# A chunked linear-attention and expert-layer kernel: carried state held as 128x32, small array tiles for its products, two copies moved from GpSimd to VectorE

**Trace summary.** The page is one execution under the profiler, slowest core; times in us unless marked ns, Lnnn a source line. Parts: engine busy times, 40 slices in busy tenths (PEclk is TensorE's granted clock), DMA queues, the critical chain, the costliest instruction groups (busy, mean ns, idle before and its releaser), DMA issues.

```text
span 357.1 us, 14243 instructions
## 1 busy us (share of the span) xinstructions
PE 319.6 (90%) x5230; PEld 266.3 (75%) x5230; DVE 267.3 (75%) x581; ACT 221.0 (62%) x474; POOL 244.5 (68%) x292
## 2 busy tenths in 40 slices
PE   0699997799998899999989999999999997999960
PEld 0699665566666667677678999999899996999950
DVE  4993571699998898888807999988777775778730
ACT  1455987566565564555536777656677775777740
POOL 6342172589999889999919999930077775777873
PEclk9999999999999999999969999999999999999996
DMA  8688077224434211221161111111244543454432
GB/s 227 233 292 266 1 190 197 80 62 116 125 110 121 90 48 56 63 75 51 49 217 43 33 29 45 29 29 44 62 65 69 68 62 46 63 74 62 39 31 22
DMA packets 47257, 32.01 MB, mean 90 GB/s; under 512 B 12502, under 2 KB 44886, under 8 KB 46902
## 3 DMA queue, kind: packets, MB, share of 16 engines
q1 hardware_dynamic: 39270, 23.07, 24.1%
q0 software_dynamic: 7504, 7.95, 13.0%
q10 hardware_dynamic: 432, 0.28, 0.3%
HBM read 18.10 MB, written 13.19 MB: 88 GB/s over the span
## 4 chain that ended last, share of the span: by engine, by line
PE 76%; POOL 5%; issue 4%; DMA 3%; ACT 2%; DVE 2%; SPq 1%; POOLq 1%; ACTq 0%; DVEq 0%
PE PS L1043 73%; POOL out L591 3%; POOL small L576 2%; PE PS L1228 1%; PE PS L1087 1%; DMA C<-k_scr 1%; DMA lbc_scr<-C 1%; DMA elb_scr<-C 1%; POOLq L127 1%; POOL rows L579 0%; DMA dR<-lbc_scr 0%; SPq L380 0%; ACT Z L612 0%; DVE F L990 0%; ACT L648 0%
## 5 line engine op out<-in xcount | busy, mean ns | idle before, releaser
L591 POOL DMA_INDIRECT out<-F,ids x44 | 68.3, 1552 | 48.2 <-DVE ids L980 29.6
L1043 PE MATMUL PS<-C 64*32 64x64 f32 (+3 forms) x2816 | 83.5, 265 | 6.4 <-issue 4.3
L1043 PEld LDWEIGHTS PS<-C 64*32 64x32 f32 (+3 forms) x2816 | 57.9, 118 | 30.0 <-issue 15.4
L990 DVE TENSOR_TENSOR F<-F,PS 128x512 f32<-128x512 f32 x76 | 51.5, 685 | 23.7 <-PE PS L1043 11.8
L1043 PE MATMUL PS<-C,W 128*128 128x256 f16 (+1 forms) x534 | 62.3, 273 | 3.3 <-DVE C L984 2.3
L742 ACT ACTIVATE F<-PS 128x512 f32<-128x512 f32 x76 | 45.5, 598 | 25.2 <-PE PS L1043 18.8
L1043 PEld LDWEIGHTS PS<-C,W 128*128 (+1 forms) x534 | 52.0, 99 | 10.5 <-issue 4.3
L996 DVE TENSOR_TENSOR F<-F 128x512 f16<-128x512 f32 x76 | 52.5, 705 | 4.1 <-ACT F L747 1.5
L747 ACT ACTIVATE F<-F 128x512 f16<-128x512 f32 x76 | 47.2, 628 | 12.4 <-DVE F L990 9.6
L687 ACT ACTIVATE C<-PS 128x512 f32<-128x512 f32 x64 | 38.2, 597 | 24.8 <-PE PS L1043 22.1
L1043 PE MATMUL PS<-xh,W 128*128 (+1 forms) x256 | 45.9, 278 | 0.8 <-DVE F L990 0.4
(11 more groups left out here) (135 smaller groups left out, 552.8 us busy)
## 6 DMA issues: line engine op xcount, KB each, us to landing
F<-w SPq DMA_DIRECT2D x8, 512.0 KB
xsort<-C POOLq DMA_DIRECT2D x1, 2860.0 KB, 9.0
C<-xsort SPq DMA_DIRECT2D x22, 130.0 KB
x_sb<-x SPq DMA_DIRECT2D x8, 256.0 KB, 5.5
k_scr<-C SPq DMA_DIRECT2D x8, 256.0 KB, 3.8
C<-k_scr SPq DMA_DIRECT2D x32, 64.0 KB
out<-x_sb SPq DMA_DIRECT2D x16, 128.0 KB, 1.8
C<-elb_scr SPq DMA_DIRECT2D x30, 64.0 KB, 2.1
```

Source lines behind the costliest of these rows:

```text
L591: pool.indirect_dma_start(out, bass.IndirectOffsetOnAxis(ap=ids[:, k:k + 1], axis=0), ysb[:, n % 2, t, :], None, compute_op=ALU.add).then_ ...
L990: dve.tensor_tensor(silu[:, half, :], silu[:, half, :], PS[:, 3 + 4 * half, :], ALU.mult).then_inc(S["f_h"], 1)
L1043: return pe.matmul(out_, lhsT, rhs, start=start, stop=stop)
```

**Old kernel.**

| what | value |
|---|---|
| time, median of 3 | 360.08 us (359.4 to 362.65) |
| profiled execution: its time, its span | 358.95 us, 357.1 us |
| busy share of the span: PE, DVE, POOL, ACT | 90%, 75%, 68%, 62% |
| busy us in 90 to 120 us of the span: PE, DVE, POOL | 27.86, 28.11, 27.76 |
| busy us in 150 to 180 us of the span: PE, DVE, POOL | 28.37, 23.81, 26.57 |
| `low_w` on DVE (L826) in 62 to 120 us | 13 into one tile, mean 910 ns |
| `low_w` on DVE (L826) in 120 to 180 us | 4, means 887 and 941 ns |
| masking of the state product (L949), 32 times | first at 62.2, last at 175.5 us |
| spreading of the queries on POOL (L540), two steps that follow each other | start at 149.02 and 152.47 us |

**Computes.**

```python
def step(S, inputs):                       # one chunk of tokens, all heads
    qb, kb, vb, lb = inputs                # lb: running sum of the log decay
    o_inter = einsum('bhid,bhde->bhie', qb * exp(lb)[..., None], S)
    A = einsum('bhid,bhjd->bhij', qb, kb)
    A = A * exp(where(mask, lb[..., :, None] - lb[..., None, :], -inf))
    o_intra = einsum('bhij,bhjd->bhid', A, vb)
    tot = lb[..., -1]
    kd = kb * exp(tot[..., None, None] - lb[..., None])
    S_new = exp(tot)[..., None, None] * S + einsum('bhjd,bhje->bhde', kd, vb)
    return (S_new, o_inter + o_intra)
```

**Patch.** The state and its masked product become 128x32: each group of four heads (32 partitions) keeps only its own 32 columns. The product of keys and values is made by eight small array tiles (64 rows, 32 columns) in place of two of 128 columns, and the state's product with the queries by eight of 32x32 in place of two of 128x128. The mask `hmask` (a 0/1 table of 16 columns) is dropped for `hsel` (4 columns). VectorE makes the decayed keys and spreads the values, for the next chunk at the end of its step. TensorE makes the second half's exponents ahead of the state product, and the next chunk's first exponents ahead of the attention values; VectorE multiplies the first half's scores ahead of the masking, the second half's after the state's first update; ScalarE takes the first exponential ahead of the copy of chunk n-2's output. The hunks that drop `hmask` from the constants are left out.

```diff
...
--- before.py
+++ after.py
@@ -275,8 +274,8 @@
         xrow = C.take([P, 2, BT, ROW])
         xsh = C.take([P, 2, BW], F16)
         xsl = C.take([P, 2, BW], F16)
-        state = C.take([P, 2, NS, D])
-        um = C.take([P, 2, NS, D])
+        state = C.take([P, 2, NS, QR])
+        um = C.take([P, 2, NS, QR])
 
         def v_of(rows_, b):
 
@@ -528,42 +527,20 @@
                 pool.tensor_tensor(q_dec[:, b, :], qT[:, c * P:(c + 1) * P], elb_now[:, b, :], ALU.mult
                                    ).then_inc(S["pool_qd"], 1)
 
-            def spread_values(n):
-                b, c = n % 2, chunk(n // 2, n % 2)
-                wait(pool, S["pe_av"], n - 1)
-                pool.tensor_copy(v_of(slice(0, P), b), v_sb[:, c, :].rearrange("p (q h e) -> p q h e", q=HQ, h=HQ)
-                                 ).then_inc(S["pool_v"], 1)
-
             def spread_queries(n):
                 b, c = n % 2, chunk(n // 2, n % 2)
                 wait(pool, S["pe_a"], n - 1)
                 pool.tensor_tensor(qblk[:, b], qT[:, c * P:(c + 1) * P].unsqueeze(1).broadcast_to([P, HQ, P]),
                                    cc("hsel").unsqueeze(2).broadcast_to([P, HQ, P]), ALU.mult).then_inc(S["pool_qb"], 1)
 
-            def decayed_keys(n):
-                b, c = n % 2, chunk(n // 2, n % 2)
-                wait(pool, S["pe_u"], n - 1)
-                pool.tensor_tensor(kd[:, b, :].rearrange("p (h d) -> p h d", d=HD),
-                                   k2[:, c, :].rearrange("p (h d) -> p h d", d=HD),
-                                   sdec[:, c, :].unsqueeze(2).broadcast_to([P, H, HD]), ALU.mult
-                                   ).then_inc(S["pool_kd"], 1)
-
             for n in range(2):
                 pool.wait_ge(S["drained"], piece_of(n * NGRP // 2, 2) + 1)
                 spread_queries(n)
-                spread_values(n)
-            pool.wait_ge(S["sdec"], 1)
-            for n in range(2):
-                decayed_keys(n)
             grown_queries(0)
             scatter(0)
             pool.wait_ge(S["drained"], NPIECE)
             for n in range(2, NCH):
-                if n == 3:
-                    pool.wait_ge(S["late_v"], NGRP - NEARLY)
                 spread_queries(n)
-                decayed_keys(n)
-                spread_values(n)
                 grown_queries(n - 1)
                 scatter(n - 1)
             grown_queries(NCH - 1)
@@ -686,13 +663,13 @@
                         wait(act, S["dve_p"], 2 * n + half - 1)
                         act.activation(ebuf[:, half, :], PS[:, 0, :], ACT.Exp).then_inc(S["act_e"], 1)
 
+                    if has(0):
+                        decays(0)
                     if has(2):
                         act.wait_ge(S["pe_av"], n - 1)
                         wait(act, S["pe_w"], n - 3)
                         act.activation(oT[:, b, :].rearrange("p (s i) -> p s i", s=NS), PS[:, 5:7, 0:SUB], ACT.Copy
                                        ).then_inc(S["act_ot"], 1)
-                    if has(0):
-                        decays(0)
                     if known and n == 0:
                         act.wait_ge(S["grow_ps"], 1)
                         act.activation(elb_now.rearrange("p b t -> p (b t)"), PS[:, 7, 0:2 * P], ACT.Exp
@@ -920,6 +897,27 @@
                 dve.tensor_scalar(v_sb[:, g * GRP:(g + 1) * GRP, :].rearrange("p c d -> p (c d)"),
                                   PS[:, late_bank(g), :], 1.0 / WS, None, ALU.mult).then_inc(S["late_v"], 1)
 
+            def spread_values(n):
+                b, c = n % 2, chunk(n // 2, n % 2)
+                wait(dve, S["pe_av"], n - 1)
+                dve.tensor_copy(v_of(slice(0, P), b), v_sb[:, c, :].rearrange("p (q h e) -> p q h e", q=HQ, h=HQ)
+                                ).then_inc(S["dve_v"], 1)
+
+            def decayed_keys(n):
+                b, c = n % 2, chunk(n // 2, n % 2)
+                wait(dve, S["pe_u"], n - 1)
+                dve.tensor_tensor(kd[:, b, :].rearrange("p (h d) -> p h d", d=HD),
+                                  k2[:, c, :].rearrange("p (h d) -> p h d", d=HD),
+                                  sdec[:, c, :].unsqueeze(2).broadcast_to([P, H, HD]), ALU.mult
+                                  ).then_inc(S["dve_kd"], 1)
+
+            dve.wait_ge(S["blocks_zero"], 1)
+            dve.wait_ge(S["drained"], NEARLY)
+            for n in range(2):
+                spread_values(n)
+            dve.wait_ge(S["drained"], piece_of(NGRP // 2, 2) + 1)
+            dve.wait_ge(S["sdec"], 1)
+            decayed_keys(0)
             late_values(NEARLY)
 
             dve.wait_ge(S["gates"], 2)
@@ -944,23 +942,25 @@
 
                     if has(0):
                         low_w(n)
-                        dve.wait_ge(S["pe_u"], n + 1)
-                        wait(dve, S["dve_s0"], n - 1)
-                        dve.tensor_tensor(um[:, b].rearrange("p s (h e) -> p s h e", e=HD),
-                                          PS[:, 5:7, P:2 * P].rearrange("p s (h e) -> p s h e", e=HD),
-                                          cc("hmask").unsqueeze(1).unsqueeze(3).broadcast_to([P, NS, H, HD]),
-                                          ALU.mult).then_inc(S["dve_um"], 1)
                         if n == 0:
                             for v in range(4):
                                 dve.wait_ge(S[f"k_out{v}"], 16 * (NGRP // 4))
                         scores(0)
-                        scores(1)
+                        dve.wait_ge(S["pe_u"], n + 1)
+                        wait(dve, S["dve_s0"], n - 1)
+                        dve.tensor_tensor(um[:, b].rearrange("p s (k e) -> p s k e", e=HD),
+                                          PS[:, 5:5 + NS, P:P + QR].rearrange("p s (k e) -> p s k e", e=HD),
+                                          cc("hsel").unsqueeze(1).unsqueeze(3).broadcast_to([P, NS, HQ, HD]),
+                                          ALU.mult).then_inc(S["dve_um"], 1)
                         if n == 0:
                             dve.wait_ge(S["dec"], 1)
                         dve.wait_ge(S["dve_um"], n + 1)
                         wait(dve, S["pe_i"], n - 1)
                         dve.scalar_tensor_tensor(state[:, b, 1, :], state[:, b, 0, :], dec[:, bass.ds(c * NS, 1)],
                                                  um[:, b, 0, :], ALU.mult, ALU.add).then_inc(S["dve_s1"], 1)
+                        if n == 0:
+                            decayed_keys(1)
+                        scores(1)
                         if n == 0:
                             late_values(NEARLY + 1)
                     if has(1):
@@ -969,6 +969,12 @@
                         dve.wait_ge(S["dve_s1"], n)
                         dve.scalar_tensor_tensor(state[:, u, 0, :], state[:, u, 1, :], dec[:, bass.ds(cu * NS + 1, 1)],
                                                  um[:, u, 1, :], ALU.mult, ALU.add).then_inc(S["dve_s0"], 1)
+                    if 0 < n < NCH - 1:
+                        if n == 1:
+                            dve.wait_ge(S["drained"], NPIECE)
+                            dve.wait_ge(S["late_v"], NGRP - NEARLY)
+                        decayed_keys(n + 1)
+                        spread_values(n + 1)
 
             for i in range(CPB):
                 attend(i)
@@ -1172,15 +1178,18 @@
                         last.then_inc(S["grow_ps"], 1)
                         by_tokens(NEARLY, late_bank(NEARLY), 2).then_inc(S["late_piece"], 1)
                         pe.wait_ge(S["late_v"], 1)
-                    pe.wait_ge(S["pool_kd"], n + 1)
-                    pe.wait_ge(S["pool_v"], n + 1)
+
+                    pe.wait_ge(S["dve_kd"], n + 1)
+                    pe.wait_ge(S["dve_v"], n + 1)
                     wait(pe, S["act_ot"], n - 1)
-                    for s in range(NS):
-                        tok = slice(s * SUB, (s + 1) * SUB)
-                        last = mm(PS[:, 5 + s, P:2 * P].rearrange("p (q h e) -> p q h e", q=HQ, h=HQ),
-                                  kd[tok, b, :], v_of(tok, b))
+                    exponents(1)
+                    for q in range(HQ):
+                        rq = slice(q * QR, (q + 1) * QR)
+                        for s in range(NS):
+                            tok = slice(s * SUB, (s + 1) * SUB)
+                            last = mm(PS[rq, 5 + s, P:P + QR].rearrange("p (k e) -> p k e", e=HD),
+                                      kd[tok, b, rq], v_of(tok, b)[:, q])
                     last.then_inc(S["pe_u"], 1)
-                    exponents(1)
                     if known and n == 0:
                         pe.wait_ge(S["elb_first"], 1)
                         by_tokens(NEARLY + 1, late_bank(NEARLY + 1), 2).then_inc(S["late_piece"], 1)
@@ -1190,8 +1199,6 @@
                     pe.wait_ge(S["act_ot"], n - 1)
                     wait(pe, S["act_attn"], n - 2)
                     mm(PS[:, 7, 0:D], oT[:, b, :], wo_sb[:]).then_inc(S["pe_w"], 1)
```

(21 more changed lines are left out.)

**Predicted.** GpSimd was taken to bound the loop's later steps, with VectorE just as full in the earlier ones; gains of 5.6 and 2.4 us over 16 steps each, 8 us reaching the end, gave 352 us, range 343 to 361.

**After the run.** Slower: a run takes 21.6% more time than it did.

The kernel became slower: 439.02 us against 360.17 us, medians of ten executions each (434.44 to 439.97, and 358.11 to 367.42), a ratio of 1.2165 with a 95% interval of 1.2114 to 1.2217. The profiled execution of after took 434.32 us. Now and then an execution of a kernel comes out over 1.5% above the kernel's fastest, at a lower granted clock; ratios and differences leave such executions out.

The account below looks back on a forecast made before the run.

Parts of the forecast that it names:

- GpSimd alone set the later steps: Later half of the chunk loop before: GpSimd's five operations, 3.44 us, set the step of 3.45 us.
- The 0.39 us ahead of the state product: Chunk loop before, later half: TensorE was said to wait 0.39 us for GpSimd ahead of the state product.
- The sizes on VectorE: Chunk loop: masking 0.42 to 0.2 us, state updates 0.3 to 0.4 each, moved operations adding 0.5 to 0.8; about level.
- The feared outcome: VectorE's moved operations take 0.7 us each beside GpSimd; VectorE needs 0.2 us more every step, 366 us; slower given 0.13.
- the last term of the new path around a step: Chunk loop step after the change: state product, next exponents and attention values together take 1.3 us.
- The other terms: New path around a step: scores on TensorE 0.7 us, their first multiplication 0.68, masking 0.2.
- small handovers: New path around a step: small handovers, given no size of their own, within about 3.1 us in all.
- The full clock of the loop: Chunk loop after the change: the prediction named no clock and gave no size for a change in it.
- The hoped-for gain: Chunk loop: 0.35 us a later step, 0.15 an earlier one, 8 us in all; over 1% faster given 0.66.

**Why the time came out slower.**

**The main cause** is where GpSimd's scatter came to stand. GpSimd, relieved of two operations, is no longer full; the grown queries that it makes ahead of its scatter wait for TensorE's state product, and the scatter follows 0.6 us behind them, beside the 64 small products of scores and values, which come next on TensorE. These stand still for 1.05 us in a step at full clock and go on only 0.3 us after the scatter's end, so such a step takes 4.82 us. With the 32 scatters left out, an undisturbed step takes 3.52 us, and the kernel 389.2 us in place of 439.0: some 50 of the 79 us lost. With the scatter moved behind these products and nothing else changed the kernel took 394.4 us; with arithmetic of the same length in each scatter's place, 391.1.

**The clock** about doubles that loss. In 72 to 84 us TensorE was busy for 9.80 us, where it had been for 11.49 before; at 84.4 us the granted clock fell to 1.2 GHz and stayed there to the loop's end, with 6.12 us a step. With the scatters left out the stretch had 11.50 busy us, and the later clock averaged 0.72 to 0.77 in place of 0.50. That the holes bring the clock down is inferred from this order; no run changed the clock alone, and at the loop's start, from 63.9 to 70.7 us, it was at half with the scatters and without them.

**The prediction, step by step.** It said 352 us, with a range of 343 to 361; 439.0 was measured.

- That GpSimd alone set the later steps of the kernel before, with 3.44 us of work in a step of 3.45, is not shown. GpSimd was nearly full, but so was TensorE: its matmuls covered all 20.56 us from 151.48 to 172.04. The 0.39 us ahead of the state product, read as TensorE's wait for GpSimd, is not shown to be one: GpSimd's decayed keys had ended 0.46 us and its copy of the values 0.22 us before that load, and the same 0.39 us stands behind the scores in after, where it is put down to "issue". With GpSimd relieved and the scatters gone, an undisturbed step was still 3.52 us.
- The sizes on VectorE were right in sum: masking 0.22 us (0.2 foreseen), updates 0.25 and 0.54 (0.3 to 0.4 each), keys and copy together 0.51 (0.5 to 0.8). The feared outcome, moved operations of 0.7 us each that make VectorE the limit, did not come: VectorE was busy for 7.78 of 12 us.
- The step that failed is the last term of the new path around a step, which was to be about 3.1 us long: "state product, next exponents, values 1.3". It measured 2.86 us, and 1.57 without the scatter. The term counted TensorE's instructions as if they ran alone. The other terms held: scores 0.75 us (0.7 foreseen), first multiplication 0.60 (0.68), masking 0.26 from its start to the next operation's (0.2); the state's first update, 0.35, was hidden in "small handovers". The whole is 4.82 us instead of 3.1.
- Behind that stands a question that was not asked: where does each of GpSimd's remaining operations land once GpSimd waits for others? Before, it was late by its own fullness, and the scatter stood beside wide products, of which those that can be followed were not held up.
- The full clock of the loop was taken over without a word. It belongs to the kernel before: in after 26 of the 31 steps ran at half clock, at 6.12 us.

**What stays open** is the rest, 389.2 us without any scatter against 357.5 to 362.5 for before on the same chip, some 29 us. The hoped-for gain was not there to be had: even an undisturbed step without scatters, 3.52 us, is only 0.13 shorter than the mean step of before and no shorter than its later ones of 3.45. TensorE is busy for 11.50 of 12 us there, as full as it was before (11.49), and its weight loading stands idle at hand-overs between groups of products for 1.36 us a step where it was 0.92. On top come the breaks of 1 us and the stop of 4 us in TensorE's stream and the part of the loop at half clock. These were not taken apart further.

**What to carry to other kernels.**

When work is taken off an engine that is full, follow what that engine issues next, and above all what its transfers' issuing will newly stand beside: here a scatter that came to stand some 1.8 us later in the step cost 1.3 us a step at full clock, much more than the 0.76 us that GpSimd was relieved of. Look in the timeline for "issue" gaps in TensorE's loads that end a fixed time after another engine's instruction, and tell "the engine is busy" from "it issues a DMA" by putting arithmetic of the same length in its place and by looking when the transfer's packets move. Take the granted clock as a result of the schedule: a change that opens holes in TensorE's work may pay for them twice.

**What the runs showed of the hardware.**

- While GpSimd issues an indirect DMA (0.99 us), bursts of TensorE products in tiles 64 rows by 32 columns stand still or finish late, until 0.24 to 0.53 us after the issue's end. It was seen in after, in both kernels with one part of the change alone, with the scatter moved and with the collision forced on the kernel before. Two groups of products 118 or 128 rows deep and 128 columns wide, exponents and output projection, finished while the same scatter ran. The scatter's packets moved only after the products had gone on. Arithmetic of GpSimd of the same length cost next to nothing (391.1 against 389.2 us). By what path the scatter reaches TensorE, and which shapes beside these it holds up, the runs don't show.
- The Trainium skill, "SBUF — State Buffer", section "SBUF: two separate sides", says that on the engines' side of the memory only the port pair of VectorE and GpSimd brings contention, and that TensorE never waits for anyone. The trace shows TensorE held up beside a scatter that GpSimd issues, 1.05 us in a step at full clock; if the memory is where it waits, the measurement decides against the page.
- At some changes of tile shape weight loading stands idle: in after 0.39 us behind the scores and 0.23 us behind the exponents at full clock, 0.76 and 0.44 us at half clock; at the others it was under 0.1 us at full clock. The Trainium skill, "TensorEngine Tiling (Array Packing)", section "Key Properties", says that a change of tiling mode drains TensorE; the idle time at these two agrees with that, and the trace gives its size.
- Where TensorE's program jumps back to go through its eight steps again, its weight loads stop for 3.7 to 4.1 us in the five kernels with the small products of the state, and for 0.6 us in the kernel before and in the one with the wide products put back. The small products make its program longer (5998 loads in place of 5230); what the stop waits for, the runs don't show.
